# Attention, routed experts and shared network on one core: stages one and three laid out anew, no ring of row buffers in stage two

## Chip, cores and metric

One core of one Trainium2 chip runs the kernel. The metric is the device time of one launch in microseconds (us). TensorE (PE), VectorE (DVE), ScalarE (ACT), GpSimd (POOL) and SyncE (SP) run side by side and meet at semaphores.

## Reference

The input x is 4 x 1024 x 256, float32. It is normalised per row, and two branches read the result:

```python
xn = layernorm(x)
q, k, v, u = (heads(xn @ W) for W in (Wq, Wk, Wv, Wu))   # 16 heads of 16
kv = sum over the sequence of (relu(k) / 4).T @ v        # 16 x 16 per head
a = relu(q) / 4 @ kv
s = (a / rms(a) * silu(u)) @ Wo
```

The second branch is a mixture of 16 experts with the best 4 of 16 by softmax of xn @ gate_w.T, each expert silu(xn @ g.T) * (xn @ u.T) @ w2.T with an inner width of 176, and a shared network of the same form with an inner width of 704, times sigmoid(xn @ sgate_w.T). The result is x + s * silu(shared + routed).

## The kernel before

The kernel has three blocks, one behind the other; a block begins when all engines have ended the one before.

Matrix products that must be nearly exact in float32 are made of three products in the faster type float32r, of high and low parts: hi*hi, hi*lo, lo*hi. So each operand is first split: ScalarE (or GpSimd) writes the high part, VectorE (or GpSimd) subtracts it from the whole.

**`attention`.** Four sequences, a batch each (`Fori` over b), 1024 tokens in four units of 256. For a unit VectorE normalises (`normalise`), TensorE transposes, ScalarE and VectorE split (`xs_hi`, `xs_lo`), TensorE makes k and v, u with the router's logits, q, and the sums kv (L572 to L604). SyncE writes the normalised rows to HBM (`xnd`, L271), loads the next x (L273), and copies both parts into `xT_hi` and `xT_lo` (L276, L277), which hold all tokens for the last block. The tail of a batch follows: the best four experts of each token, their ranks by small products (`ranks`), head outputs (L629), squares, `inverse_norms`, transposes, `head_out` (L640). `deal` gives each token its four rows in `xg`, a buffer in HBM with a range for each expert. SyncE reads the batch's rows back (`xrow`, L288), and GpSimd writes them there with 32 indirect DMAs of 128 rows (L313). After the last batch VectorE makes the tables of tiles (`tile_tables`), SyncE writes zero rows behind each expert's last (L296), and the first expert's weights are split.

**`routed_experts`.** The rows of each expert are worked through in tiles of 256; here there are 71. Tile numbers and row numbers are read at run time. SyncE's loop (L901) loads tile g + 4 into one of four buffers (`ring`, L908), and stores the result of tile g to `yg` (L914). VectorE copies a buffer into `rows` (L1037), TensorE transposes it (L1074), ScalarE and VectorE split it (L989, L1042). `Ffn.up` makes three groups of six products, the transposes of tile g + 1 between the first and the second; then `down` of tile g - 1 (L727). ScalarE writes `y` (L997) behind the two high parts of the next tile (L739, L748). GpSimd splits the next expert's weights (L829, L834), and between experts one of four pieces of the shared network's weights (`shared_piece`, L956, L961).

**`shared_and_finish`.** Eight units of 512 tokens, six steps each: `up` makes gate and up products of 128 inner columns (L1339), ScalarE applies silu, VectorE multiplies and splits, `down` adds into the output's banks (L1349). GpSimd gathers four routed rows for each token (L1188), eight indirect DMAs for a tile of 256 tokens, 128 in all, into two buffers `ye`. ScalarE starts the weighted sum (`begin`, L1209), VectorE adds the other three (`add`, L1270), then the shared part (`total`, L1281); silu, times s, plus x (`gated`, `product`, `result`), and SyncE stores (L1173).

The order on each engine is written out by hand. The loop of SyncE in the routed stage, cut:

```python
with sp.Fori(0, tiles) as g:
    sp.wait_ge(copied, g + 1)
    row = sp.value_load(route["tile_row"][0:1, bass.ds(g + RING, 1)], ...)
    sp.wait_ge(landed, g * 16 + 16 * RING)
    sp.dma_start(ring[...g % RING...], xg[bass.ds(row, T), :]...)
    sp.wait_ge(y_ready, g + 2)
    sp.wait_ge(stored, g * 16 + 32)
    sp.dma_start(yg[bass.ds(g * T, T), :]..., y[...g % 2...])
```

## Time and profile before

| | |
|---|---|
| median of 3 runs | 790.53 us (788.91 to 792.53) |
| profiled execution, its own time | 789.88 us |
| its span, first to last instruction | 788.2 us |
| PE busy | 664.5 us, 84% |
| DVE busy | 538.4 us, 68% |
| ACT busy | 357.9 us, 45% |
| POOL busy | 383.0 us, 49% |
| DMA | 125.31 MB, mean 159 GB/s |
| mean granted clock of TensorE | 0.940 of full speed |

All rows come from the profiled execution. A time in a timeline is counted from the start of the span: start, duration, engine, line of the kernel, operation, output <- input, and in square brackets how long the engine was idle before it and what released it. PE is the matmul, DMA a transfer; SPq is SyncE's queue, on which an issue has a duration of its own. A window lists busy us and, in parentheses, the number of instructions for PE, weight loads (PEld), DVE, ACT and POOL, then the granted clock as a share of full speed, the share of time in which the DMA engines were busy, and GB/s. A busy time of PE is modelled, since its matmuls overlap.

### The profile page before, as it was taken

To read this page: it belongs to the slowest core of one execution; us is meant where nothing else is said; L and a number is where in the kernel's file an instruction comes from. 1 tells how busy PE (TensorE), PEld (TensorE's weight loads), DVE (VectorE), ACT (ScalarE), POOL (GpSimd) and SP (SyncE) were. 2 spreads that over 40 slices of the span, in tenths; PEclk is the share of its full clock that TensorE was granted. 3 is DMA by queue.
4 is the path that set the end of the run, shared out by engine and by line. 5 is a ranking of instruction groups with operands and counts; after the bars stand their busy time and mean duration, and the time that the engine had idled before them with its cause. 6 is when DMAs were issued, how large, how long until landed. Compare 5 with 4: busy or idle time off the path is not lost. (4 is left out here: it accounts for less than half of the span.)

```text
span 788.2 us, 18640 instructions
## 1 busy us (share of the span) xinstructions
PE 664.5 (84%) x4520; PEld 604.7 (77%) x4521; DVE 538.4 (68%) x1542; ACT 357.9 (45%) x822; POOL 383.0 (49%) x466
## 2 busy tenths in 40 slices
PE   3969969968960089898999989999969999999994
PEld 2957947857850089898999989999958888888883
DVE  5685695684786257878766766777634777676776
ACT  3436426426431045555555555565533344334342
POOL 0027547457366426666333333345026766666761
PEclk9989989979985579999999999999989999999997
DMA  5453844835755344655544545554443543445532
GB/s 175 150 185 128 270 157 155 268 128 168 250 199 201 139 129 155 192 185 194 187 155 151 166 142 164 166 157 129 134 146 87 154 128 109 132 138 143 150 113 78
DMA packets 95453, 125.31 MB, mean 159 GB/s; under 512 B 9264, under 2 KB 84400, under 8 KB 95280
## 3 DMA queue, kind: packets, MB, share of 16 engines
q1 hardware_dynamic: 80384, 78.82, 31.0%
q0 software_dynamic: 15024, 46.02, 18.7%
q8 instruction: 13, 0.21, 0.1%
q14 instruction: 32, 0.26, 0.1%
HBM read 64.25 MB, written 52.17 MB: 148 GB/s over the span
## 5 line engine op out<-in xcount | busy, mean ns | idle before, releaser
L313 POOL DMA_INDIRECT xg<-w_raw,row_b x128 | 128.8, 1006 | 135.9 <-issue 91.8
L1188 POOL DMA_INDIRECT ye<-yg,row x128 | 129.9, 1015 | 92.1 <-issue 38.5
L829 POOL CAST w_hi<-w_raw 128x256 fp32r<-128x256 f32 x75 | 32.8, 480 | 143.5 <-PE e_psD L727 139.5
L1074 PE MATMUL e_psX<-ident,rows 128*128 128x128 f32 x288 | 45.3, 281 | 46.7 <-DVE rows L1057 38.4
L739 ACT CAST e_hm_s<-e_hm 64x256 fp32r<-64x256 f32 x71 | 28.8, 406 | 102.8 <-PE e_psD L727 102.8
L1074 PEld LDWEIGHTS e_psX<-ident,rows 128*128 128x128 f32 x288 | 33.0, 142 | 50.6 <-DVE rows L1057 38.8
L1224 ACT CAST h_hi<-h 128x512 fp32r<-128x512 f32 (+1 forms) x48 | 29.8, 620 | 74.2 <-DVE h L1251 68.1
L834 POOL TENSOR_TENSOR w_lo<-w_raw,w_hi 128x256 fp32r<-128x256 f32 (+1 forms) x75 | 60.3, 837 | 1.2
L1042 DVE TENSOR_TENSOR x_lo<-e_psX,x_hi 128x512 f32 (+1 forms) x72 | 49.8, 692 | 11.7 <-ACT x_hi L989 9.5
L753 DVE TENSOR_TENSOR e_hm<-e_psM,e_sgm 64x256 f32<-64x256 f32 x71 | 30.3, 426 | 33.1 <-ACT e_sgm L734 30.0
L758 DVE TENSOR_TENSOR e_hm_s<-e_hm,e_hm_s 64x256 fp32r<-64x256 f32 x71 | 37.2, 524 | 20.2 <-ACT e_hm_s L739 19.0
L713 PE MATMUL e_psM<-x_hi,w_hi 128*128 x142 | 43.3, 305 | 8.9 <-issue 6.2
L1037 DVE COPY rows<-ring 128x512 f32 (+1 forms) x72 | 37.7, 523 | 18.2 <-DMA ring<-xg 18.2
L989 ACT CAST x_hi<-e_psX 128x512 f32 (+1 forms) x72 | 41.8, 581 | 16.3 <-PE e_psX L1074 14.8
L1251 DVE TENSOR_TENSOR h<-s_psU,sg 128x512 f32<-128x512 f32 x40 | 27.6, 691 | 30.9 <-PE s_psU L1339 24.5
L713 PE MATMUL e_psG<-x_hi,w_hi 128*128 x142 | 46.1, 325 | 0.0
L1259 DVE TENSOR_TENSOR h_lo<-h,h_hi 128x512 fp32r<-128x512 f32 x40 | 27.6, 690 | 22.7 <-ACT h_hi L1224 22.7
L1339 PE MATMUL s_psG<-xT_hi,wsh_hi 128*128 128x512 f32 x96 | 38.6, 402 | 4.9 <-PEq L888 4.9
L727 PE MATMUL e_psD<-w_hi,e_hm_s 128*128 128x256 f32 x142 | 40.7, 287 | 2.3 <-DVE e_h_lo L769 2.3
L997 ACT COPY y<-e_psD 128x512 f32 x71 | 40.8, 575 | 2.0 <-PE e_psD L727 2.0
L769 DVE TENSOR_TENSOR e_h_lo<-e_h,e_h_hi 128x256 fp32r<-128x256 f32 x71 | 39.3, 554 | 2.2
L713 PE MATMUL e_psM<-x_lo,w_hi 128*128 x142 | 40.7, 287 | 0.0
(208 smaller groups left out, 2322.3 us busy)
## 6 DMA issues: line engine op xcount, KB each, us to landing
ring<-xg SPq DMA_DIRECT2D x75, 256.0 KB, 2.7
yg<-y SPq DMA_DIRECT2D x71, 256.0 KB, 2.2
w_raw<-wffn POOLq DMA_DIRECT2D x19, 640.0 KB, 4.7
xin<-x SPq DMA_DIRECT2D x18, 256.0 KB, 3.3
xnd<-xn SPq DMA_DIRECT2D x16, 256.0 KB, 2.2
xT_hi<-xs_hi SPq DMA_DIRECT2D x16, 256.0 KB, 2.9
xT_lo<-xs_lo SPq DMA_DIRECT2D x16, 256.0 KB, 3.3
yg<-zero SPq DMA_DIRECT2D x16, 256.0 KB, 3.1
```

The costliest lines, as they stand in the source:

```text
L313: nc.gpsimd.indirect_dma_start(xg, bass.IndirectOffsetOnAxis(ap=row_b[:, t, k:k + 1].bitcast(mybir.dt.uint32), axis=0), xrow[:, t, :], Non ...
L713: last = nc.tensor.matmul(pair[:, self.bank(r)], w[:, cols], xx(k), start=i == 0, stop=i == 5)
L727: last = nc.tensor.matmul(out[s], h[:, at], w[:, d], start=first and i == 0, stop=last_of_sum and i == len(ops) - 1)
L769: nc.vector.tensor_tensor(self.h0_lo[:, self.half(b)], self.h0[:, :], f32(self.h0_hi[:, self.half(b)]), ALU.subtract).then_inc(self.hl_rea ...
L834: last = nc.gpsimd.tensor_tensor(w_lo[0:rows, c:c + H], raw[0:rows, c:c + H], f32(w_hi[0:rows, c:c + H]), ALU.subtract)
L989: nc.scalar.copy(x_hi[:, :, bass.ds((g % 2) * T, T)], psX[:, :].rearrange("p (k t) -> p k t", k=KC)).then_inc(xh_ready, 1)
L997: nc.scalar.copy(y[:, bass.ds(g % 2, 1), :].rearrange("p o n -> p (o n)"), psD[:, :]).then_inc(y_ready, 1)
L1037: nc.vector.tensor_copy(rows[:, :, :], ring[:, bass.ds(g % RING, 1)].rearrange("p o s h -> p (o s) h")).then_inc(copied, 1)
L1042: nc.vector.tensor_tensor(x_lo[:, :, cols], psX[:, :].rearrange("p (k t) -> p k t", k=KC), f32(x_hi[:, :, cols]), ALU.subtract).then_inc(x ...
L1074: last = nc.tensor.transpose(psX[:, k * T + s * P:k * T + (s + 1) * P], rows[:, s, k * P:(k + 1) * P], ident[:, :])
L1188: nc.gpsimd.indirect_dma_start(ye[:, p, s, k, :], None, yg, bass.IndirectOffsetOnAxis(ap=row4[:, m * S + s, k:k + 1].bitcast(mybir.dt.uint ...
L1339: last = nc.tensor.matmul(ring[q % RING][:, :], a[:, w], xx[:, k, cols], start=i == 0, stop=i == 5)
```

## The change

- The `attention` block is written out for its four batches instead of looped. All four units' x and transposed parts of a batch stay in SBUF (`xin`, `xs_hi`, `xs_lo`), all statistics are taken ahead, and their reciprocal roots are joined with those of the head norms. The normalised rows stay in SBUF (`xn0`, `xn1`, two batches) and are dealt from there; `xnd` and its read are gone. `deal` comes at the start of the tail.
- The shared network's weights are loaded and split in this block (GpSimd), and its six steps for the last 512 tokens of each batch stand between the steps of the batch's tail. Its results are kept in `sh_out`. The split parts of the first 512 tokens go to HBM (`xsd`). Head outputs, squares and transposes are made for two token groups at a time, in one bank.
- `chosen_rows` moves from the start of the routed block to the end of this one.
- In `routed_experts` the ring is gone: rows go from HBM straight into `rows`, which TensorE transposes; SyncE's turn is now the load of tile g + 3, then the store of tile g. The pieces of shared weights leave GpSimd's loop, and the experts' weights are in plain order.
- `shared_and_finish` makes the other four units of 512 tokens, from `xsd`, with 24 steps spread over 16 tiles; the gathers have three buffers. Tiles whose shared part is in `sh_out` take it from there.

```diff
+        xsd = nc.dram_tensor("xsd", (NB, 2, P, KC, TS), F32, kind="Internal").ap()
...
+        sh_out = sb("sh_out", [P, NB * ST, H], F32, top)
...
+                def load_x(n):
+                    sp.dma_start(xin[:, n % UB], x_v[n]).then_inc(x_in[n % UB], 16)
...
+                for i in range(SHARED):
+                    size = min(SPIECE, NB * ST * H - i * SPIECE)
+                    sp.dma_start(wsh_raw[:, i * SPIECE:i * SPIECE + size], wffn[E + i][:, 0:size]).then_inc(wsh_in, 16)
+                sp.dma_start(sg[:, 0, 0:H], wffn[E + SHARED - 1][:, SPIECE - H:SPIECE]).then_inc(wsh_in, 16)
+                sp.dma_start(wo_sb[:, :], wo).then_inc(s_w, 16)
                 sp.wait_ge(consts_set, 1)
...
-                        sp.wait_ge(xs_ready, n + 1)
-                        sp.dma_start(f32(xT_hi[:, :, bass.ds(n * T, T)]), f32(xs_hi[:, p])).then_inc(x_copied[p], 16)
-                        sp.dma_start(f32(xT_lo[:, :, bass.ds(n * T, T)]), f32(xs_lo[:, p])).then_inc(x_copied[p], 16)
...
-                    sp.wait_ge(rows_free, b + 1)
-                    sp.sem_inc(sp_passed, 1)
-                    sp.dma_start(xrow, xnd[bass.ds(b * (TB * P), TB * P), :].rearrange("(t p) h -> p t h", p=P)).then_inc(row_in, 16)
...
+                for b in range(NB):
+                    def next_x(u):
+                        n = b * UB + u
+                        if n + UB < NUNIT:
+                            sp.wait_ge(xn_ready, n + 1)
+                            load_x(n + UB)
+                    next_x(0)
+                    next_x(1)
+                    sp.wait_ge(xs_ready, b * UB + 2)
+                    sp.dma_start(xsd[b, 0], f32(xs_hi[:, :, 0:TS])).then_inc(spilled, 16)
+                    sp.dma_start(xsd[b, 1], f32(xs_lo[:, :, 0:TS])).then_inc(spilled, 16)
...
+                    for i in range(b * CLEAR // NB, (b + 1) * CLEAR // NB):
+                        sp.dma_start(yg[(MINTILE + i) * T:(MINTILE + i + 1) * T, :].rearrange("(s p) h -> p s h", p=P),
+                                     zero[:, :, :]).then_inc(cleared, 16)
...
                 sp.wait_ge(counts_ready, NB)
...
+                sp.wait_ge(o_ps, NB * PAIRS)
+                sp.dma_start(w0_raw, wffn[0]).then_inc(w0_in, 16)
...
+                pool.wait_ge(wsh_in, 16 * (SHARED + 1))
+                pool.wait_ge(w_done, 1)
+                for c in range(0, SW, H):
+                    last = nc.gpsimd.tensor_copy(wsh_hi[:, c:c + H], raw(c))
+                last.then_inc(wsh_high, 1)
+                pool.wait_ge(wsh_high, 1)
+                for c in range(0, SW, H):
+                    rows = P if c < SW - H else HALF
+                    last = nc.gpsimd.tensor_tensor(wsh_lo[0:rows, c:c + H], raw(c)[0:rows, :], f32(wsh_hi[0:rows, c:c + H]), ALU.subtract)
...
+                for b in range(NB):
                     pool.wait_ge(rows_ready, b + 1)
...
                         for k in range(TOPK):
                             nc.gpsimd.indirect_dma_start(
                                 xg, bass.IndirectOffsetOnAxis(ap=row_b[:, t, k:k + 1].bitcast(mybir.dt.uint32), axis=0),
-                                xrow[:, t, :], None).then_inc(dealt, 16)
-                    pool.wait_ge(dealt, b * DEAL + DEAL)
+                                xn[b % 2][:, t, :], None).then_inc(dealt, 16)
...
+                def shared_out(b):
+                    act.wait_ge(down_ps, (b + 1) * STEPS)
+                    for i in range(2):
+                        last = nc.scalar.copy(sh_out[:, b * ST + i * S:b * ST + (i + 1) * S, :].rearrange("p t h -> p (t h)"),
+                                              psD[i][:, :])
+                    last.then_inc(sh_ready, 1)
...
+                def statistics(n):
+                    dve.wait_ge(x_in[n % UB], 16 * (n // UB + 1))
+                    t = n % UB * S
                     for s in range(S):
...
+                def deal(b):
+                    dve.wait_ge(rank_ps, b + 1)
...
+                    if b:
+                        dve.wait_ge(rows_free, b)
+                    nc.vector.tensor_scalar(row_b[:, :, :], slot8[:, :, 0:TOPK], 1.0, None, ALU.subtract).then_inc(rows_ready, 1)
...
+                def inverse_norms(b, g, between):
+                    half = slice(g * NSQ // 2, (g + 1) * NSQ // 2)
+                    dve.wait_ge(p_done, b * PAIRS + (g + 1) * PAIRS // 2)
+                    link(nc.vector.tensor_scalar(ms[:, half], ms[:, half], 1.0 / HEAD, 1e-24, ALU.mult, ALU.max))
+                    inverse(slice(half.start, half.stop + (TB if g and b < NB - 1 else 0)), between)
...
+                nc.vector.tensor_copy(wp_hi[:, :, CL:CL + NG], wp_lo[:, :, CL:CL + NG]).then_inc(w_done, 1)
+                for n in range(1, UB):
+                    statistics(n)
+                inverse(slice(NSQ + S, NSQ + TB))
                 dve.wait_ge(s_w, 80)
-                link(nc.vector.tensor_tensor(route["count"][:, :], before[:, :], ebase[:, :], ALU.subtract))
-                link(tile_tables(nc, link, start, ebase, route, tmp))
+                nc.vector.tensor_copy(before[:, :], ebase[:, :])
+                nc.vector.tensor_copy(tri[:, :], tri_f[:, :])
+                for b in range(NB):
+                    n, i, q = b * UB, b * PAIRS, b * STEPS
...
+                    logits(n + 3)
+                    choose(b)
+                    if more:
+                        statistics(n + UB + 3)
+                    keep_heads(b)
+                    deal(b)
+                    hidden(q)
+                    low(q)
+                    mean_square(i)
+                    hidden(q + 1)
+                    low(q + 1)
+                    mean_square(i + 1)
+                    inverse_norms(b, 0, lambda k: hidden(q + 2) if k == 5 else low(q + 2) if k == 10 else None)
+                    mean_square(i + 2)
+                    hidden(q + 3)
+                    normed(i)
+                    low(q + 3)
+                    normed(i + 1)
+                    mean_square(i + 3)
+                    inverse_norms(b, 1, lambda k: hidden(q + 4) if k == 5 else low(q + 4) if k == 10 else None)
+                    normed(i + 2)
+                    normed(i + 3)
+                    if more:
+                        normalise(n + UB)
+                    hidden(q + 5)
+                    low(q + 5)
+                    if more:
+                        low_x(n + UB)
+                    else:
+                        link(nc.vector.tensor_tensor(route["count"][:, :], before[:, :], ebase[:, :], ALU.subtract))
+                        link(tile_tables(nc, link, start, ebase, route, tmp))
+                routing_weights(NB - 1)
+                link(chosen_rows(nc, link, route, moved, there))
...
+                def up(q):
+                    b, j = q // STEPS, q % STEPS
+                    outs = ((psG, j * P, gate_ps), (psU, (SCH + j) * P, up_ps)) if j < SCH else ((psG, 2 * SCH * P, gate_ps),)
+                    for bank, c, made in outs:
+                        if j == 0 and bank is psG:
+                            pe.wait_ge(q_ready, (b + 1) * UB)
+                        elif j == 0:
...
+                            pe.wait_ge(sg_ready, q)
+                        else:
+                            pe.wait_ge(h_made, q)
...
+                for b in range(NB):
...
+                    gates(n + 2)
...
+                    queries(n + 3)
+                    key_value_sums(n + 3)
+                    if b == 0:
+                        pe.wait_ge(s_w, 80)
+                    ranks(b)
+                    if b == 0:
+                        pe.wait_ge(wsh_ready, 1)
+                    up(q)
+                    outputs(i)
+                    up(q + 1)
+                    down(q)
+                    outputs(i + 1)
+                    up(q + 2)
+                    down(q + 1)
+                    outputs(i + 2)
+                    up(q + 3)
+                    down(q + 2)
+                    outputs(i + 3)
+                    up(q + 4)
+                    turn(i)
+                    down(q + 3)
+                    head_out(i)
+                    turn(i + 1)
+                    up(q + 5)
+                    head_out(i + 1)
+                    down(q + 4)
+                    turn(i + 2)
+                    down(q + 5)
+                    head_out(i + 2)
+                    turn(i + 3)
+                    if b < NB - 1:
+                        transpose_x(n + UB)
+                    head_out(i + 3)
...
-                def load(g, slot):
+                def load(g):
                     row = sp.value_load(route["tile_row"][0:1, bass.ds(g, 1)], min_val=0, max_val=E * CAP - T)
-                    sp.dma_start(ring[:, slot], xg[bass.ds(row, T), :].rearrange("(s p) h -> p s h", p=P)).then_inc(landed, 16)
-                for g in range(RING):
-                    load(g, g)
-                    sp.wait_ge(landed, 16 * (g + 1))
-                tiles = sp.value_load(route["first"][0:1, E:E + 1], min_val=1, max_val=NTILE - 4)
-                with sp.Fori(0, tiles) as g:
-                    sp.wait_ge(copied, g + 1)
+                    sp.wait_ge(xT_ps, g)
                     sp.sem_inc(passed["sp"], 1)
-                    row = sp.value_load(route["tile_row"][0:1, bass.ds(g + RING, 1)], min_val=0, max_val=E * CAP - T)
-                    sp.wait_ge(landed, g * 16 + 16 * RING)
-                    sp.sem_inc(passed["sp"], 1)
-                    sp.dma_start(ring[:, bass.ds(g % RING, 1)].rearrange("p o s h -> p (o s) h"),
-                                 xg[bass.ds(row, T), :].rearrange("(s p) h -> p s h", p=P)).then_inc(landed, 16)
+                    sp.dma_start(rows[:, :, :], xg[bass.ds(row, T), :].rearrange("(s p) h -> p s h", p=P)).then_inc(landed, 16)
+                def store(g):
                     sp.wait_ge(y_ready, g + 2)
                     sp.sem_inc(passed["sp"], 1)
                     sp.wait_ge(stored, g * 16 + 32)
                     sp.sem_inc(passed["sp"], 1)
                     sp.dma_start(yg[bass.ds(g * T, T), :].rearrange("(s p) h -> p s h", p=P),
                                  y[:, bass.ds(g % 2, 1)].rearrange("p o (s h) -> p (o s) h", s=S)).then_inc(stored, 16)
-                sp.wait_ge(landed, tiles * 16 + 16 * RING)
+                for g in range(LAG):
+                    load(g)
+                tiles = sp.value_load(route["first"][0:1, E:E + 1], min_val=E, max_val=NTILE - 4)
+                with sp.Fori(0, tiles - (LAG - 1)) as g:
+                    load(g + LAG)
+                    store(g)
+                for i in range(LAG - 1):
+                    store(tiles - (LAG - 1) + i)
+                sp.wait_ge(landed, tiles * 16 + 16)
                 sp.sem_inc(passed["sp"], 1)
                 sp.wait_ge(stored, tiles * 16 + 32)
                 sp.sem_inc(passed["sp"], 1)
...
-                    copy_rows(g + 2)
...
-                link(chosen_rows(nc, link, route, moved, there))
-                dve.wait_ge(landed, 16)
...
-                    pe.wait_ge(copied, g + 1)
+                    pe.wait_ge(landed, g * 16 + 16)
...
+        def blocks(m):
+            if m < 2:
+                return range(m * 3, m * 3 + 3)
+            return range(min(NQ, STEPS + (m - 2) * 3 // 2), min(NQ, STEPS + (m - 1) * 3 // 2))
...
+                    if m < NB - 1:
+                        load_late(m + 1)
                     sp.wait_ge(yo_ready, m + 1)
...
+                def total(m):
+                    dve.wait_ge(f_added, added(m))
+                    if late(m):
+                        dve.wait_ge(down_ps, (m // 4 + 1) * STEPS)
...
+                        t = tile_of(m) + s
+                        if late(m):
+                            of = psD[m // 4 % 2][m % 4 - HU][:, s * H:(s + 1) * H]
+                        else:
+                            of = sh_out[:, m // 4 * ST + m % 4 * S + s, :]
```

Functions that keep their bodies but lose their loop variable, declarations of buffers and semaphores, and the host's reordering of weights are left out.

## Rows read from the trace of the kernel before

**Rows 1.** Windows by stage, all engines: busy time (count), clock, DMA share, GB/s.

```profile
68.50:124.20 55.70, 46.39 (x296) 40.34 (x296) 39.65 (x187) 25.56 (x62) 31.98 (x33) 0.94 0.58 189
237.00:270.00 33.00, 0.00 (x0) 0.00 (x0) 13.06 (x36) 3.63 (x6) 20.77 (x21) 0.54 0.44 151
270.00:584.00 314.00, 284.60 (x2276) 274.97 (x2276) 221.01 (x465) 169.12 (x428) 123.22 (x202) 0.97 0.50 162
584.00:788.20 204.20, 190.43 (x1072) 165.52 (x1072) 137.76 (x256) 81.67 (x145) 129.86 (x128) 0.97 0.42 124
```

**Rows 2.** Timeline of POOL, attention stage: first deals and the next block.

```profile
108.05 0.97 POOL L313 DMA_INDIRECT xg<-w_raw,row_b  x1 [14.27 <-DVE row_b L502]
...
163.59 0.97 POOL L313 DMA_INDIRECT xg<-w_raw,row_b  x1 [14.28 <-DVE row_b L502]
...
269.52 0.31 POOL L926 MEMSET w_lo<- 64x256 f32 x1 [3.29 <-POOLq L246]
```

**Rows 3.** Timeline of DVE at the end of the attention stage.

```profile
238.99 0.28 DVE L516 TENSOR_REDUCE den<-prob 128x8 f32<-128x128 f32 x1 [3.91 <-ACT gate L363]
...
252.54 0.41 DVE L823 TENSOR_TENSOR w_lo<-q_sb,w_hi 64x256 fp32r<-64x256 f32 x1
269.87 0.43 DVE L809 TENSOR_SCALAR y<-slot 128x512 f32<-128x512 f32 x1 [16.92 <-PEq L246]
...
274.62 0.43 DVE L1057 COPY rows<-ring 128x512 f32<-128x512 f32 x1
```

**Rows 4.** Timelines of PE and then ACT, early tiles of the routed stage.

```profile
287.35 0.28 PE L713 MATMUL e_psM<-x_hi,w_hi 128*128 x1
...
288.09 0.66 PE L1074 MATMUL e_psX<-ident,rows 128*128 128x128 f32 x4
...
291.21 0.28 PE L713 MATMUL e_psM<-x_hi,w_hi 128*128 x1
...
291.47 0.41 ACT L739 CAST e_hm_s<-e_hm 64x256 fp32r<-64x256 f32 x1 [1.52 <-PE e_psD L727]
```

**Rows 5.** Timelines of ACT and then SP, a later tile of that stage.

```profile
394.58 0.41 ACT L739 CAST e_hm_s<-e_hm 64x256 fp32r<-64x256 f32 x1 [1.51 <-PE e_psD L727]
...
395.19 0.58 ACT L997 COPY y<-e_psD 128x512 f32 x1
...
396.29 0.39 SPq L914 DMA_DIRECT2D yg<-y  x1
398.48 0.38 SPq L908 DMA_DIRECT2D ring<-xg  x1
```

**Rows 6.** The tile `ring`: its copies, VectorE's waits (us, times), its loads.

```profile
L1037 DVE COPY rows<-ring x72: 415/427/1352, 278.1 to 575.8; 128x512 f32 x71, 128x512 f32<-128x512 f32 x1
...
  DMA ring<-xg: 18.2, 15
...
DMA to landing us min/median/max: 2.5/2.7/5.3
```

**Rows 7.** Windows as in rows 1, a stretch with pauses of PE.

```profile
332.00:336.00 4.00, 2.77 (x23) 2.55 (x22) 2.92 (x7) 1.49 (x4) 2.21 (x4) 1.00 0.66 174
```

**Rows 8.** Timeline of POOL in the last stage: gathers.

```profile
584.84 1.02 POOL L1188 DMA_INDIRECT ye<-yg,row  x1 [33.29 <-POOLq L888]
...
604.59 0.95 POOL L1188 DMA_INDIRECT ye<-yg,row  x1 [0.30 <-issue]
607.96 0.94 POOL L1188 DMA_INDIRECT ye<-yg,row  x1 [2.42 <-ACT f L1209]
...
751.10 0.95 POOL L1188 DMA_INDIRECT ye<-yg,row  x1 [3.28 <-ACT f L1209]
```

**Rows 9.** The page's costliest groups: busy, mean ns, idle before and its releaser.

```profile
L1188 POOL DMA_INDIRECT ye<-yg,row x128 | 129.9, 1015 | 92.1 <-issue 38.5
...
L834 POOL TENSOR_TENSOR w_lo<-w_raw,w_hi 128x256 fp32r<-128x256 f32 (+1 forms) x75 | 60.3, 837 | 1.2
```

**Rows 10.** The chain of waits that ended last: start, us, what.

```profile
772.55 2.67 DMA ye<-yg,row
```

More of the change, by code:

```diff
@@ new lines, in turn @@
+                def turn(i):
+                    pe.wait_ge(at_ready, i + 1)
+                    if i % PAIRS:
+                        pe.wait_ge(aT_ready, i)
+                    else:
+                        pe.wait_ge(rank_read, i // PAIRS + 1)
+                    for s in range(2):
+                        for k in range(KC):
+                            last = nc.tensor.transpose(psT[:, (s * KC + k) * P:(s * KC + k + 1) * P],
+                                                       u_sb[:, i % PAIRS * 2 + s, k * P:(k + 1) * P], ident[:, :])
+                    last.then_inc(aT_ps, 1)
@@ new lines, in head_out @@
+                def head_out(i):
+                    pe.wait_ge(aT_ready, i + 1)
+                    if i % PAIRS:
+                        pe.wait_ge(s_done, i)
+                    else:
+                        pe.wait_ge(unit_out, (i // PAIRS + 1) * UB)
+                    for s in range(2):
+                        for k in range(KC):
+                            last = nc.tensor.matmul(psW[:, s * H:(s + 1) * H], aT[:, s, k], wo_sb[:, k * H:(k + 1) * H],
+                                                    start=k == 0, stop=k == KC - 1)
+                    last.then_inc(s_ps, 1)
@@ new lines, in down, with part @@
+                def down(q):
+                    b, j = q // STEPS, q % STEPS
+                    d = slice(SD + j * H, SD + (j + 1) * H)
+                    def part(a, w, s, start, stop):
+                        return nc.tensor.matmul(psD[s // S][:, (s % S) * H:(s % S + 1) * H], a[:, q % 2, s * P:(s + 1) * P], w[:, d],
+                                                start=start, stop=stop)
+                    if j == 0:
+                        pe.wait_ge(kv_ready, (b + 1) * UB * S)
+                        pe.wait_ge(kvb_ready, b + 1)
+                    pe.wait_ge(hi_ready, q + 1)
+                    if j == SCH:
+                        pe.wait_ge(lo_ready, q + 1)
+                    for s in range(ST):
+                        part(h_hi, wsh_hi, s, j == 0 and s % S == 0, False)
+                    for s in range(ST):
+                        last = part(h_hi, wsh_lo, s, False, j == SCH and s % S == S - 1)
+                    if j < SCH:
+                        pe.wait_ge(lo_ready, q + 1)
+                        for s in range(ST):
+                            last = part(h_lo, wsh_hi, s, False, False)
+                    last.then_inc(down_ps, 1)
@@ L846, in routed_experts @@
         y = sb("y", [P, 2, S * H], F32, ctx)
-        moved, there = (y[:, i, :].rearrange("p (t e) -> p t e", e=E) for i in range(2))
         ffn = Ffn("e_", sb, psum, sem, ctx, 1)
@@ L1367, in _ @@
                 up(0)
-                for q in range(1, NU * STEPS):
+                for q in range(1, NQ):
                     up(q)
                     down(q - 1)
-                down(NU * STEPS - 1)
+                down(NQ - 1)
 def kernel(**inputs):
```

915 lines of the change are left out of this document (474 added, 441 removed).

## The prediction

> **What bounds the kernel now.** I read the stages first, then in each the engine that sets the pace, then the waits on it. The windows cut the run at the stage borders [rows 1]: attention and routing to about 270 us, the routed stage to 584, shared units and finish to the end. One attention batch (68.5 to 124.2) has TensorE busy 46.4 of 55.7 us; from 237 to 270 it is idle. The routed stage is 284.6 of 314 busy, the last 190.4 of 204.2. So TensorE bounds all three, except for the hole before 270.
>
> The hole is GpSimd's. A batch is dealt to HBM by 32 indirect writes; the deals of two batches begin 55.5 us apart, and the last block ends 3.3 us behind its last write, at 269.5 [rows 2]. VectorE ends its part (weights of the router, tile tables, low half of w0) at 253.0, and behind the border still needs 269.9 to 274.6 for `chosen_rows` [rows 3].
>
> In the routed stage 72 row copies go from 278.1 to 575.8, so a tile takes 297.7/71 = 4.19 us; VectorE waited 15 times, 18.2 us in all, for rows to land [rows 6]. Rows are hardly early even with a ring of four. That is where the change cuts, so I take this stage as a loop of waits.
>
> **The routed stage.** I follow one tile. TensorE starts the four transposes of the next tile at 288.09, then gate, up and the down product of the tile before; ScalarE's high part, which waits for that down product, starts at 291.47, 3.38 us later, and the next up at 291.21 [rows 4]. ScalarE then makes high, high, y: from 394.58 to 395.77 is 1.19 us. SyncE issues the store at 396.29, 0.52 after y; it takes 0.39; the load of a later tile is issued at 398.48, 1.80 behind that (loop branch, reading the row number, address sums) [rows 5]. A load lands 2.7 us after issue at the median, 2.5 to 5.3 [rows 6]. From transposes through store and load to landed rows: 3.38 + 1.19 + 0.52 + 0.39 + 1.80 + 2.7 = 9.98 us.
>
> Today the load behind the store of tile g is that of g + 5, and the loop closes over three tiles (with the 0.43 us copy, some 10.5/3 = 3.5 us a tile), under TensorE's own 3.86, the step from one up (287.35) to the next [rows 4]. After the change SyncE's turn is load(g + 3), store(g), so the load behind store(g) is that of g + 4, into the only buffer. down(g), and so y(g), stands behind the transposes of g + 2. So transposes(g + 2), down(g), y(g), store(g), load(g + 4), transposes(g + 4): 10.0 us for two tiles, 5.0 a tile. The other loop through the single buffer (landing 2.7, transposes about 0.5, issue about 0.4) is 3.6 us and doesn't bind.
>
> Late landings: the 18.2 us of waits today come from landings well above the median. In the new loop nothing hides them but the other of two interleaved chains; half of 18 to 25 us over 71 tiles is 0.15. I take 5.15. Below, the bound is 4.75 (landing 2.5, a turn 0.3 shorter because one wait fewer stands in it); above, 5.4 (all the lateness paid). 71 x (5.15 - 4.19) = **+68 us**, bounds +40 and +86. What goes: 72 copies on VectorE, which is no bound, so nothing, and if it were hidden by nothing it would be 31 us; the four shared pieces leave GpSimd, which waited there for TensorE, so nothing. Pauses at expert borders fall into TensorE's new 1.2 us of slack; they are in the 4.19.
>
> Clock: in 332 to 336 TensorE was busy 2.77 of 4 us and kept the full granted clock [rows 7]; the new loop leaves it busy 3.86 of 5.15, 75%, with pauses of some 1.3 us. I take the full clock. The Trainium skill, "Trainium Kernel Development and Optimization", Best Practices, speaks against this change: double-buffer, so that transfers overlap compute. [...]
>
> **The attention stage.** Each batch tail gains the shared network for 512 tokens. Its price stands in the last stage, where TensorE bounds and every second gather group waits for such a unit: (751.10 - 607.96)/6 = 23.9 us [rows 8]. TensorE per batch: 46.4 + 23.9 = 70.3. From it goes the part of the old tail that ran at a lower clock (the window's mean is 0.94; some 2 us), and to it come waits in the new order (1 to 3 us, an estimate: table loads of ScalarE at the batch border, VectorE's fuller tail). I take 69.5, bounds 66 and 74. The second batch began at 68.5, so the first, one step of 55.5 earlier, at 13. TensorE's end: 13 + 4 x 69.5 = 291, before about 237.
>
> What covers the rest: the last deal now starts behind the ranks, ahead of the shared steps. It stood 108.05 - 68.5 = 39.6 us into the batch with four mean squares ahead of it; now about 33. It lasts 32 x 1.315 = 42 (price below). 221.5 + 33 + 42 + 3.3 = 299.8. VectorE: its last low half in the batch ends some 5.5 us ahead of TensorE, at 285.5 (an estimate: two output products and a few short steps stand behind it), then router weights, tables and split, 252.95 - 238.99 = 13.96 us, and `chosen_rows`, 4.7, moved here [rows 3]: 304.2. So VectorE ends the stage, near 305 against 269.5. The move saves about 1 us behind the border, where rows are now waited for instead. One wait more stands at the start: VectorE waits for wo, queued last, ahead of the second unit's rows; +1.5 (below). Net **+36**, bounds +20 (batch 66) and +55 (batch 74).
>
> Priced at nothing: the round trip of xn through HBM and the copies into xT, which ran beside TensorE; the unrolled loops; the split of wproj, worth about 2 us to the first product and given back by three statistics ahead of the second unit. The shared weights are split on GpSimd in batch 0: 17 casts and 17 subtractions, at most 34 x 0.84 = 28.6 us [rows 9]. With some 4.6 MB queued up to them they land at about 20 us (an estimate; at the 189 GB/s of the busiest window of [rows 1] it would be 26; 17 to 30), so they are ready by 41 to 58 and wanted at about 47. I take 0; the bound, 10, is inside the range. wo, at the same place in the queue, is wanted at 19.5: 1.5, bound 10. SyncE's 16 tail writes and the load of w0 stand ahead of VectorE's split and are done by about 290.
>
> **The last stage.** TensorE's work halves (4 x 23.9 = 96 us). The 128 gathers remain: 1.015 us each [rows 9] and 0.30 between two, as ahead of 604.59 [rows 8], so 1.315, and the last starts 127 x 1.315 = 167 us behind the first (584.84 now). With three buffers a group waits for the tile three back, done about 12 us earlier, so no wait is left. It lands 2.7 after its start; then begin, six adds, two totals, silu, product, result, store: 9 us, against 788.2 - 775.2 = 13.0 now, where four totals and two tiles stood last [rows 10]. 584.8 + 167 + 2.7 + 9 = 763.5, **-24.7**; I take -23 for a pause or two. Bounds -27 and -10 (if TensorE, working in bursts, falls to half clock it needs 192 us).
>
> **Sum.** The profiled execution took 789.9 us, 1.7 more than its span and 0.6 under the median of 790.5. 789.9 + 36 + 68 - 23 = 870.9; I say 871, against 790.5.
>
> **Rivals.**
> 1. SyncE's turn is no loop: reading the row number overlaps other work, and rows come in time. For it: landing plus transposes alone fit in 3.6 us. Against: the 1.80 us from store to load stand in the trace, and none of it can start before the store's own wait ends. Then the stage keeps 4.19 or wins its waits (-8): 789.9 + 36 - 8 - 23 = 795.
> 2. Faster: as 1, and the shared steps fill TensorE's gaps wholly; a batch of 64 gives 36 - 22 = +14, so 789.9 + 14 - 8 - 23 = 773. It decides when rows land within about 4.6 us after TensorE begins the up behind down(g); my sum has them at 6.6. Against: both must hold.
> 3. The loop binds but is shorter: landings of 2.5 and a turn of 1.3 give 4.6 a tile, +29, so 832.
> 4. TensorE's clock falls in the routed stage, since it now waits in every tile. Its 3.86 at most doubles: 7.7 a tile, 71 x 3.5 = +249, some 1050; half of the time so, 950. Against: work without pauses brings the clock back, and [rows 7]. The Trainium skill, "TensorE: Matmul & The Clock Gate", HAM oscillation, describes such a loop, cooled anew in every tile by its wait for a transfer; the window from 332 on doesn't show it here.
>
> **Chances.** Forecast (840 to 890) 0.76; rival 1 0.08; rival 2 0.05; rival 3 (822 to 840) 0.06; rival 4, or above 890 otherwise, 0.05. The range 824 to 890 leaves out rivals 1, 2 and 4. This kernel's runs lie within 0.3% of their median, and 0.5% is about what can be told from no change. Faster 0.06 (rival 2, a part of 1), same 0.04, slower 0.90.
>
> **What would show it.** Routed stage: transposes about 5.1 us apart, TensorE waiting about 1 us for DMA rows ahead of most of them, full clock, 360 to 370 us from the first to the last. Attention: batches of 69 to 70 us, the next block at about 306, VectorE last. Last stage: gathers back to back, about 178 us in all. Wrong would be transposes less than 4.3 us apart, or batches under 64 us.

## The result and the profile after

The changed kernel takes 860.03 us, the median of 4 runs (853.52 to 862.36), against 791.10 (788.91 to 792.53) for the kernel before: a ratio of 1.086, 95% interval 1.083 to 1.089. Slower, as predicted, and 11 us under the 871 that I named. The profiled execution took 860.49 with a span of 858.6.

The stages first. The rows are windows of the changed kernel, columns as in [rows 1]: one batch of attention, the routed stage, two stretches of it, the last stage.

```profile
48.71:114.48 65.77, 65.33 (x427) 59.04 (x426) 39.30 (x138) 30.49 (x63) 32.49 (x32) 1.00 0.33 113
296.00:664.00 368.00, 291.47 (x2233) 276.29 (x2234) 171.39 (x349) 170.18 (x418) 95.07 (x166) 0.96 0.40 126
380.00:440.00 60.00, 47.34 (x345) 45.23 (x344) 26.59 (x55) 26.54 (x66) 14.71 (x26) 0.92 0.43 129
440.00:460.00 20.00, 16.52 (x134) 15.94 (x133) 9.86 (x20) 9.54 (x24) 6.57 (x11) 0.99 0.33 105
664.00:858.60 194.60, 115.06 (x581) 98.01 (x579) 109.46 (x215) 55.67 (x107) 131.19 (x128) 0.79 0.52 156
```

TensorE fills the batch at the full clock (2.4 GHz), where it filled 46.4 of 55.7 us before [rows 1]. In the routed stage it works as long as before (291 against 285 us) in 54 us more time. In the last it is busy for 115 of 195 us.

The routed stage hangs on its row buffer. The rows are the tile `rows` of the changed kernel: its transposes and loads, what they waited for and who (us, times), and the landing.

```profile
L1279 PE MATMUL e_psX<-ident,rows x288: 270/273/476, 303.2 to 665.4; 128*128 128x128 f32 x144
...
L1144 SPq DMA_DIRECT2D rows<-xg x72: 372/383/420, 297.4 to 662.3; - x72
...
  DMA rows<-xg: 182.3, 110
...
  PE e_psX L1279: 84.9, 51
...
DMA to landing us min/median/max: 2.5/2.7/5.8
```

The same transposes in the kernel before, from its tile `rows`:

```profile
L1074 PE MATMUL e_psX<-ident,rows x288: 270/272/475, 275.1 to 573.4; 128*128 128x128 f32 x144
```

From first to last transposes: 362.2 us against 298.3, so 5.10 a tile against 4.20. Where VectorE waited 15 times for rows [rows 6], TensorE now waits ahead of 51 of the 72 tiles: 22.1 of the 84.9 us are the wait for the first rows, the other 62.8 stand in the loop. The landing has not changed; only its place has.

One pass of the loop, in timelines of TensorE, ScalarE and SyncE of the changed kernel, in this order:

```profile
442.40 0.60 PE L1279 MATMUL e_psX<-ident,rows 128*128 128x128 f32 x4
448.24 0.66 PE L1279 MATMUL e_psX<-ident,rows 128*128 128x128 f32 x4 [1.59 <-DMA rows<-xg]
452.09 0.61 PE L1279 MATMUL e_psX<-ident,rows 128*128 128x128 f32 x4
457.88 0.66 PE L1279 MATMUL e_psX<-ident,rows 128*128 128x128 f32 x4 [1.82 <-DMA rows<-xg]
...
446.35 0.57 ACT L1222 COPY y<-e_psD 128x512 f32 x1
...
447.45 0.40 SPq L1151 DMA_DIRECT2D yg<-y  x1
449.32 0.39 SPq L1144 DMA_DIRECT2D rows<-xg  x1
```

Transposes at 442.40, y done at 446.92 (4.52 later), store issued 0.53 behind it, 0.40 for the issue, the load 1.47 behind that, the next but one transposes at 452.09, 2.77 after the load: 9.69 us for two tiles. The other chain, from 448.24 to 457.88, took 9.64, and it is the one that sets the pace here: its transposes wait for their rows (1.59 and 1.82 us), while those at 442.40 and 452.09 show no wait, with rows that land just ahead of them (449.32 + 2.7 = 452.0). So the gaps alternate: 5.84, 3.85, 5.79, the short one being TensorE's own step.

The border of attention, in GpSimd's and VectorE's timelines (first deals of three batches, the 18th deal of the last one, last deal, next block; the end of the last split). It answers to [rows 2, 3].

```profile
48.71 1.17 POOL L335 DMA_INDIRECT xg<-xn,row_b  x1 [13.07 <-DVE row_b L539]
...
114.48 0.96 POOL L335 DMA_INDIRECT xg<-w_raw,row_b  x1 [23.85 <-DVE row_b L539]
...
246.05 0.96 POOL L335 DMA_INDIRECT xg<-w_raw,row_b  x1 [23.86 <-DVE row_b L539]
...
271.76 0.98 POOL L335 DMA_INDIRECT xg<-w_raw,row_b  x1 [3.35 <-issue]
...
291.96 0.97 POOL L335 DMA_INDIRECT xg<-w_raw,row_b  x1 [0.30 <-issue]
296.08 0.31 POOL L1172 MEMSET w_lo<- 64x256 f32 x1 [3.15 <-POOLq L259]
...
293.92 0.41 DVE L1074 TENSOR_TENSOR w_lo<-q_sb,w_hi 64x256 fp32r<-64x256 f32 x1
```

The last deal ends at 292.93, its block 3.15 later. VectorE ended at 294.33, and the block did not wait for it: the step behind the last deal took as long where VectorE had ended 16 us earlier (3.29 [rows 2, 3]). So GpSimd still ends the stage, but by 1.8 us only.

The last stage, in GpSimd's timeline: first and last gather, answering to [rows 8].

```profile
675.89 1.04 POOL L1413 DMA_INDIRECT ye<-yg,row  x1 [40.31 <-POOLq L1135]
...
844.84 0.94 POOL L1413 DMA_INDIRECT ye<-yg,row  x1 [0.30 <-issue]
```

From the chain of waits that ended last, answering to [rows 10]: the landing of that gather, and VectorE ahead of the last group's sums.

```profile
844.84 2.81 DMA ye<-yg,row
...
849.12 0.70 DVE fg L1507
...
849.85 0.69 DVE w_raw L1515
850.54 0.46 DVE f L1487 x2
```

169.0 us for 128 gathers back to back, 2.8 to land, 11.0 to the end.

The balance, cut at first and last transposes: 303.2 - 275.1 = +28.1 ahead of the routed stage, 362.2 - 298.3 = +63.9 in it, 193.2 - 214.8 = -21.6 behind it; together 70.4, the two spans' difference.

### The profile page after: what moved, and what is told of

Its sections match the earlier page's. It is cut to its first block and busy times, and to the rows that moved or that the text cites. A ratio compares the mean times of both kernels' runs of the same rounds, so it can differ in the third digit from the quotient of the medians.

```text
span 858.6 us, 16860 instructions
## 1 busy us (share of the span) xinstructions
PE 672.0 (78%) x4516; PEld 613.3 (71%) x4517; DVE 463.5 (54%) x1211; ACT 351.7 (41%) x777; POOL 377.3 (44%) x464
## 5 line engine op out<-in xcount | busy, mean ns | idle before, releaser
L1279 PE MATMUL e_psX<-ident,rows 128*128 128x128 f32 x288 | 48.5, 293 | 85.3 <-DMA rows<-xg 84.9
L335 POOL DMA_INDIRECT xg<-w_raw,row_b x64 | 66.9, 1045 | 69.6 <-DVE row_b L539 47.7
L335 POOL DMA_INDIRECT xg<-xn,row_b x64 | 65.0, 1015 | 55.8 <-DVE row_b L539 36.9
L1214 ACT CAST x_hi<-e_psX 128x512 f32 (+1 forms) x72 | 41.9, 582 | 71.7 <-PE e_psX L1279 70.9
L1085 POOL TENSOR_TENSOR w_lo<-w_raw,w_hi 128x256 fp32r<-128x256 f32 (+1 forms) x75 | 54.6, 759 | 1.2
L1553 PE MATMUL s_psD<-wsh_hi,h_hi 128*128 128x256 f32 x96 | 19.3, 330 | 39.2 <-ACT h_hi L1449 39.2
L1553 PEld LDWEIGHTS s_psD<-wsh_hi,h_hi 128*128 128x128 f32 x96 | 16.2, 222 | 44.7 <-ACT h_hi L1449 42.2
L1449 ACT CAST h_hi<-h 128x512 fp32r<-128x512 f32 (+1 forms) x24 | 14.9, 619 | 69.7 <-DVE h L1469 65.9
L964 PE MATMUL e_psU<-x_hi,w_hi 128*128 x142 | 41.7, 294 | 0.0
L964 PE MATMUL e_psG<-x_hi,w_lo 128*128 x142 | 41.7, 293 | 0.0
L964 PE MATMUL e_psU<-x_lo,w_hi 128*128 x142 | 41.7, 293 | 0.0
L964 PE MATMUL e_psU<-x_hi,w_lo 128*128 x142 | 41.6, 293 | 0.0
```

The source lines that it names most:

```text
L335: nc.gpsimd.indirect_dma_start(xg, bass.IndirectOffsetOnAxis(ap=row_b[:, t, k:k + 1].bitcast(mybir.dt.uint32), axis=0), xn[b % 2][:, t, :] ...
L964: last = nc.tensor.matmul(pair[:, self.bank(r)], w[:, cols], xx(k), start=i == 0, stop=i == 5)
L1085: last = nc.gpsimd.tensor_tensor(w_lo[0:rows, c:c + H], raw[0:rows, c:c + H], f32(w_hi[0:rows, c:c + H]), ALU.subtract)
L1214: nc.scalar.copy(x_hi[:, :, bass.ds((g % 2) * T, T)], psX[:, :].rearrange("p (k t) -> p k t", k=KC)).then_inc(xh_ready, 1)
L1279: last = nc.tensor.transpose(psX[:, k * T + s * P:k * T + (s + 1) * P], rows[:, s, k * P:(k + 1) * P], ident[:, :])
L1553: return nc.tensor.matmul(psD[b % 2][s // S][:, (s % S) * H:(s % S + 1) * H], a[:, q % 2, s * P:(s + 1) * P], w[:, d], start=start, stop=stop)
```

## Experiments

**Loads one tile further ahead.** The loop is made to close over three tiles; the buffer stays single, and one load more than needed is issued.

```
-        LAG = 3
+        LAG = 4
...
-                with sp.Fori(0, tiles - (LAG - 1)) as g:
+                with sp.Fori(0, tiles - 2) as g:
                     load(g + LAG)
                     store(g)
...
```

> The changed kernel with the row loads one more tile ahead of the stores in SyncE's order: load(g+4), store(g) in place of load(g+3), store(g). The row buffer stays single, the stores and the result buffers stay as they are; one more load than needed is issued at the end. Theory 1, the loop transposes(g+2), down(g), y(g), store(g), load(g+4), transposes(g+4) sets the pace: the loop now spans three tiles (9.7/3 = 3.2 us a tile), so the tile goes back to what TensorE and the single buffer need, 4.1 to 4.4 us against 5.10; 71 tiles x 0.75 to 1.0 = 53 to 71 us less, 790 to 807. Rival A, the single row buffer (load after the last transposes, 2.7 us of landing, transposes again) with its late landings of up to 5.8 us keeps the pace: at least 4.9 us a tile, 845 to 860. Rival B, the store itself or TensorE's lower clock between 380 and 500 us: no change, 858 to 862.

788.22 us, ratio to before 0.995 (0.993 to 0.997). The tile `rows` in its trace:

```profile
L1279 PE MATMUL e_psX<-ident,rows x288: 270/273/473, 301.1 to 594.7; 128*128 128x128 f32 x144
...
  DMA rows<-xg: 58.4, 25
...
  PE e_psX L1279: 27.8, 12
...
DMA to landing us min/median/max: 2.5/2.7/5.5
```

4.13 us a tile; one more tile of lead gives back 72 us, a little more than expected (788.2, where 790 to 807 was put). The order of SyncE's two commands was the whole loss of the routed stage, and rivals A and B fall: one row buffer is enough. The Trainium skill, "Trainium Kernel Development and Optimization", Best Practices, asks for double buffers so that transfers overlap compute; here the overlap is there without a second row buffer, since the transfer runs beside the rest of the tile's products (4.13 us a tile with one buffer, 4.20 with the ring before). The buffer's own loop is close below, though. The timelines of TensorE and of SyncE:

```profile
443.36 0.60 PE L1279 MATMUL e_psX<-ident,rows 128*128 128x128 f32 x4
447.15 0.62 PE L1279 MATMUL e_psX<-ident,rows 128*128 128x128 f32 x4
...
444.20 0.39 SPq L1144 DMA_DIRECT2D rows<-xg  x1
```

The load goes out 0.84 after the start of the transposes that free the buffer, and with 2.7 us to land the loop is 3.54 us, where I had put 3.6. The next transposes come 3.79 behind the ones before and show no wait for rows, so that step is TensorE's own; the buffer's loop lies some 0.25 under it.

**The other way: loads only two tiles ahead.** `LAG = 3` becomes `LAG = 2`, nothing else.

> The changed kernel with one constant turned the other way: the loads only two tiles ahead, load(g+2), store(g). Theory 1, the loop transposes, down, result copy, store, load, landing of 9.65 us (two tiles of the changed kernel took 9.64 and 9.69) now closes over one tile instead of two: 9.0 to 9.7 us a tile, 860 + 71 x 3.9 to 4.6 = 1137 to 1187. Rival, the single row buffer or the landing sets the pace, whatever the order: below 900.

1308.9 us (one run). The direction is the theory's, the size is beyond it (1137 to 1187): 11.4 us a tile. A window of its trace:

```profile
400.00:450.00 50.00, 25.67 (x133) 24.86 (x134) 9.68 (x20) 9.87 (x24) 6.16 (x11) 0.70 0.19 60
```

One pass in the timelines of TensorE, ScalarE and SyncE:

```profile
449.04 1.11 PE L1279 MATMUL e_psX<-ident,rows 128*128 128x128 f32 x4 [5.58 <-DMA rows<-xg]
460.51 1.11 PE L1279 MATMUL e_psX<-ident,rows 128*128 128x128 f32 x4 [5.67 <-DMA rows<-xg]
...
454.84 0.57 ACT L1222 COPY y<-e_psD 128x512 f32 x1
...
455.93 0.40 SPq L1151 DMA_DIRECT2D yg<-y  x1
457.81 0.39 SPq L1144 DMA_DIRECT2D rows<-xg  x1
```

From transposes to y done it is now 6.37 us, not 4.52; the rest (0.52, 0.40, 1.48, 2.70) is what it was. TensorE waits 5.6 us in every tile, its clock is granted at 0.70 in that window, and four transposes take 1.11 us, not 0.60. What the loop has gained, 1.8 us, is all in the part with TensorE's products, at the lower clock: TensorE is part of the loop, and its slower matmuls lengthen it. This is my rival 4, at a longer pause than the change itself has. The Trainium skill, "TensorE: Matmul & The Clock Gate", HAM oscillation, describes such a loop: a wait for a transfer in every tile, and each tile's products starting again at the lower clock. This trace agrees (0.70, a mean of the levels 1.2 and 2.4 GHz).

**The parts alone.** The kernel before with only its ring and copy removed, in the changed kernel's order:

```
-        ring = sb("ring", [P, RING, S, H], F32, ctx)
+        LAG = 3
...
+                    load(g + LAG)
+                    store(g)
...
-                    copy_rows(g + 2)
...
-                    pe.wait_ge(copied, g + 1)
+                    pe.wait_ge(landed, g * 16 + 16)
```

> The kernel before with the routed stage's ring of row buffers and its copy taken out, and the changed kernel's order load(g+3), store(g) put in; first and last stage as before. If the parts add up as the balance of the two traces says (+26.6 first stage, +1.5 start, +63.8 routed stage, -0.9, -20.7 last stage), this kernel is 791 + 64 = 855 (845 to 862), its tile 5.1 us. Rival, the routed stage became slower for what the new first stage leaves behind (the weights, the clock, the transfers of that kernel) and not for its own order: 800 to 830.

And the reverse of that edit in the changed kernel, so that its ring is back:

> The changed kernel with the ring of four row buffers and VectorE's copy put back into the routed stage, all else as changed. Additive theory: 860 - 64 = 796 (790 to 806), tile 4.2 us. Rival (the new stages cost the routed stage something whatever its row buffers): 815 or more.

856.57 us, ratio 1.083 (1.078 to 1.088), and 794.52, ratio 1.003 (1.001 to 1.006). The routed part costs 65.1 in the old surroundings and 860.0 - 794.5 = 65.5 in the new: it adds, whatever stages stand around it. The new first and last stage together cost 3 us. TensorE's transposes in the first of the two:

```profile
L1061 PE MATMUL e_psX<-ident,rows x288: 270/273/477, 276.2 to 640.6; 128*128 128x128 f32 x144
```

5.13 us a tile, in a kernel whose first stage is the old one.

**Is a ring worth anything once the order is right?** The kernel before, ring out and loads four ahead.

> The kernel before with only its routed stage changed: ring and copy out, and loads four tiles ahead of the stores in SyncE's order. Theory: removing the ring is by itself a small gain once the order is right (788.2 against 794.5 with the ring put back), so 791.5 - 6 = 785 (782 to 788). Rival, the gain of that pair came from the new first stage's surroundings: 790 to 793.

790.42 us, ratio 1.000 (0.998 to 1.002): no gain, as the rival said. The pair in the new surroundings differs by 6.3 us, but hardly in the tile (4.14 with the ring, 4.13 without). Its first transposes start at 304.1 against 301.1: 2.0 us of that stand in the first stage, which is the same in both (next block at 296.27 against 294.26), and 1.0 comes with the copy that the first rows now pass through; 2.0 more stand in the last stage. So ring and copy bought nothing and cost nothing in the old kernel, and my 6 us were not a property of the ring.

**What the shared steps cost a batch.** The kernel leaves out the steps of the last two batches altogether, so half of `sh_out` is never computed, and only its times are read. The edit shown for `up` stands in `down`, `silu`, `high`, `hidden` and `low` too:

```
+    SB = 2
...
                 def up(q):
+                    if q >= SB * STEPS:
+                        return
```

> The changed kernel with the shared steps in the tails of the first two batches only; those of batches 2 and 3 are left out, so that half of sh_out is never computed. Inside one run it compares batches with and without them. Theory 1, TensorE fills a batch with the steps and chains of waits set one without: batches 0 and 1 take 65.8 us with TensorE busy 65.3; without, the batch falls to some 55.5 as in the kernel before, with TensorE busy 44 to 47, so the steps bring 19 to 21 us of TensorE's work and 10 to 11 of time. Rival, the batch without the steps is shorter than before's (the old batches had transfers and waits that are gone too): 50 or less, so that the steps cost 15 or more. Next block about 20 us earlier by the first, 30 or more by the rival.

849.46 us (one run). Windows of the batch without the steps and of the start of its tail:

```profile
180.40:235.20 54.80, 46.02 (x292) 41.01 (x292) 27.54 (x107) 22.29 (x48) 31.78 (x32) 0.91 0.33 116
180.40:188.00 7.60, 3.42 (x16) 2.83 (x16) 5.12 (x17) 1.20 (x2) 5.84 (x6) 0.64 0.26 90
```

54.8 us in place of 65.8: the steps cost 11.0, though they bring 19.3 us of TensorE's time. Without them TensorE waits in the tail and its clock falls, to a mean of 0.64 in the first 7.6 us. But two batches without steps gave back 10.6 us, not 22, and the next block came 11.2 earlier, where I expected 20. The timeline of GpSimd says why:

```profile
180.42 0.97 POOL L336 DMA_INDIRECT xg<-xn,row_b  x1 [23.84 <-DVE row_b L546]
...
235.24 0.97 POOL L336 DMA_INDIRECT xg<-w_raw,row_b  x1 [13.60 <-DVE row_b L546]
...
284.93 0.31 POOL L1187 MEMSET w_lo<- 64x256 f32 x1 [3.16 <-POOLq L260]
```

From the last batch's first deal to the next block it is 49.7 us without the steps and 50.0 with them. In that batch the 32 deals cover the tail, if narrowly: VectorE, which has the steps to do too, ended 1.8 us ahead of the block in the changed kernel and 0.5 ahead in the one with loads four ahead. So the change paid at three borders, not in four batches.

**Putting the shared work where it is free.** From the kernel with loads four ahead: steps only in the tails of the batches in `SHB`, the other units in the last stage, whose token groups are reordered so that each late one follows its unit. Again `up` stands for all six:

```
+SHB = (0, 3)
...
                 def up(q):
                     b, j = q // STEPS, q % STEPS
+                    if b not in SHB:
+                        return
+                    q = rank(b) * STEPS + j
```

> The kernel with loads one tile further ahead (788.2), with the shared steps in the tails of batches 0 and 3 only; the last stage does the six other units, four late inputs buffered, token groups reordered so that each unit is due after it can be done. Theory: each border between batches costs 11.0 where the tail has steps, and the last batch's steps cost nothing since its deals end later anyway, so two borders give back 22; the last stage stays bound by its 128 gathers (six units are 6 x 23.9 = 143 us of TensorE against 168), 766 (762 to 772). Rival, the last stage's groups now wait for their units (as in the kernel before) and pay 10 or more of it back: 776 to 786.

> The same with the shared steps in the tail of batch 3 alone: seven units in the last stage. Theory: three borders give back 33; the last stage is bound by TensorE and gathers alike, 7 x 23.9 + 13 = 180 against 182.7 now: 757 (753 to 765). Rival, the alternation of two result banks and the gathers' queue collide, 10 us or more on top: 767 to 775. Rival, the tail of batch 3 does cost what the others cost: not told apart here, but then both f kernels miss alike.

> The same with the steps left out of batch 2's tail alone: five units in the last stage. Theory: one border less, 788.2 - 11 = 777 (775 to 780). With f1 and f2 it gives the price of a border three times over; if the steps cost a constant elsewhere and not at the borders, the three kernels would lie at other distances than 11 us.

> As the kernel with the steps in the tails of batches 0 and 3, but in batches 1 and 3. There the two borders without steps took 59.1 and 57.0 us in place of 54.8, with TensorE's clock granted at 0.83 and 0.88 in place of 0.91. If the fall of the clock belongs to two borders without steps that follow one with them, it goes here (border, steps, border): 54.8, 65.8, 54.8, and 769 to 773; if it comes and goes by itself, 773 to 778.

| steps in the tails of | units in the last stage | median, us | ratio to before (95%) |
|---|---|---|---|
| 0, 1, 3 | 5 | 778.86 | 0.986 (0.984 to 0.989) |
| 0, 3 | 6 | 775.72 | 0.981 (0.979 to 0.984) |
| 1, 3 | 6 | 774.13 | 0.979 (0.975 to 0.984) |
| 3 | 7 | 780.22 | 0.987 (0.981 to 0.993) |

All four beat both kernels, the best the kernel before by some 2%; it and the next are not told apart. The border's price held: steps only in batch 3 give three borders of 54.7 us (first deals at 47.05, 101.74, 156.52, 211.27), and 48.4 from there to the next block. Two of my expectations missed. With seven units (757 expected, and 775 was the end of the rival's range) the last stage took 205.1 us. A window of it in that kernel:

```profile
571.50:776.60 205.10, 170.76 (x938) 146.20 (x938) 130.18 (x244) 71.00 (x133) 128.02 (x128) 0.93 0.51 159
```

TensorE needs 170.8/7 = 24.4 us a unit, but its last product comes at 762, 26.6 us a unit behind the first (575.4), and the last two groups stand behind that. I had taken 23.9 from the stage before, whose gate and up products rotate over three banks each where these have two; whether that is the cause was not tried. And with borders 1 and 2 bare (steps in 0 and 3, 766 expected, 775.7 measured) the two batches took 59.1 and 57.0 us, not 54.8, at clocks of 0.83 and 0.88: 6.5 us. Another 5.1 stand in the last stage, 197.5 us from the last transposes to the end against 192.4 in the kernel with loads four ahead: the rival of that expectation, in part. Windows of the kernel with steps in batches 1 and 3, a bare batch, one with steps, a bare one:

```profile
48.62:105.51 56.89, 48.73 (x292) 42.99 (x293) 31.82 (x126) 21.96 (x48) 32.57 (x32) 0.88 0.38 130
105.51:171.29 65.78, 64.54 (x427) 58.35 (x426) 39.68 (x139) 30.94 (x63) 32.55 (x32) 1.00 0.37 128
171.29:228.23 56.94, 48.74 (x292) 42.99 (x293) 27.69 (x106) 21.96 (x48) 31.58 (x32) 0.88 0.32 112
```

The same 292 matmuls took 56.9 us at 0.88 and 54.8 at 0.91 in other kernels. With 774.1 us the kernel lies in the range named for a clock that comes and goes by itself (773 to 778). The order of bare and filled batches doesn't explain it: here the first bare one has no filled one ahead of it. Each kernel was profiled once, and within one profile the bare batches were nearly alike (0.91 three times, 0.88 twice, 0.83 and 0.88); what sets it off I can't say.

## Why the prediction held, and where its terms were off

| term | predicted | measured |
|---|---|---|
| ahead of the routed stage | +36 (+20 to +55) | +28.1 |
| routed stage | +68 (+40 to +86) | +63.9 |
| last stage | -23 (-27 to -10) | -21.6 |

**The loop.** Right in path and in order, shown from both sides: 11.4, 5.10 and 4.13 us a tile for loads two, three and four ahead. I priced it at 9.98, it took 9.69 and 9.64. The mis-sized term is the turn between the store's issue and the load, 1.47 and not 1.80; that is the 0.3 that I had put into the lower bound and not into the value. The 1.80 had been read from a turn with one wait more. The rest agree to 0.1: 4.57 for transposes to y (4.52), 0.52 (0.53), 0.39 (0.40), 2.7 (2.77). The 5.10 a tile hold 0.27 more than these two passes (4.83), for which I had 0.15: late landings, the lower clock and borders between experts together, not told apart. Rivals 1, 2 and 3 fall with this.

**The clock in the routed stage.** I took it as full. It was 0.92 from 380 to 440 and 0.99 from 440 to 460, 0.96 in the mean against 0.97 before [rows 1], so rival 4 was there in a small part. Ahead of the dips at 388, 399 and 437 us TensorE had waited 1.7 to 2.4 us for rows; but waits of 2.2 and 3.0 us at 342.6 and 602.7 had no dip behind them, so what set the dips off stays open. Their cost is inside the 0.27 and I did not separate it.

**The batch.** The step that failed in size is 46.4 + 23.9 - 2 + 1..3 = 69.5 where 65.8 was measured, just under my lower bound of 66. Both terms were taken at a clock under the full one. Busy time times granted clock gives the work at full clock (an estimate): a batch without the steps 46.0 x 0.91 = 41.9, a unit in the last stage 115.1 x 0.79/4 = 22.7, and in the kernel with seven units 170.8 x 0.93/7 = 22.7. 41.9 + 22.7 = 64.6 against the 65.3 measured, at 1.00. The rows before give it nearly as well: 46.39 x 0.94 = 43.6 and 190.43 x 0.97/8 = 23.1, together 66.7. So the part of the old tail at a lower clock was worth 3 to 4 us and not 2, the unit 22.7 to 23.1 and not 23.9, and of the 1 to 3 us of new waits 0.4 came.

**Who ends the stage.** I said VectorE, near 305; GpSimd's deals end it, at 296. My estimate of the deals themselves, 299.8, was nearer, but partly by luck. Three batches of 3.7 us were too much; against that the first deal came 2.7 later than I had it (48.7, not 46), and the time from the last batch's first deal to the next block was 50.0 us and not 45.3. I had priced the deals like the gathers, at 1.315 us each; most took 1.27, but a pause of 3.35 stood ahead of the 18th (271.76), as in the kernel before (3.28). VectorE came 9.9 early, not four times 3.7, since TensorE's last product ended at 281.2, 5 us behind 13 + 4 x 65.8. The real rule is shorter: three borders of 10.3 us (65.8 - 55.5), less 3.8 since the first deal came earlier (48.7; 55.5 ahead of 108.05 is 52.5 [rows 2]), give +27 at the next block, measured +26.6 (296.1 against 269.5).

**The border.** Predicted 1 us less, measured 1.5 more: 7.15 us from the block to the first transposes (296.08 to 303.23), 5.6 before. `chosen_rows` is gone from there, but the first rows, issued at 297.4, took 5.8 us to land, the longest of all, and stood bare. Moving work off a border saves nothing where a transfer stands beside it.

**The last stage.** Gathers back to back, as said: 169.0 us from first to last (167), 2.8 to land, and a tail of 11.0 where I had 9. What I had left out is the group before: its product and result (849.12 to 850.54) stand on VectorE ahead of the last group's sums, and its silu ahead of them. TensorE worked in bursts at a clock of 0.79 and it cost nothing: 115 us of 195.

**Priced at nothing, and so it was**: the shared weights' split (its last instruction at 35.3, the first deals at 48.7) and VectorE's 72 copies, hidden beside TensorE. The xn round trip was not tried alone. The wait for wo, for which I had 1.5 us, did not show; the first deal came 3.8 us earlier than before.

## What to carry to other kernels

When a queue issues both loads and stores, write down what each command waits for and close the loop: its length divided by the number of tiles it spans is a floor on the tile, and one more tile of lead lowers that floor without a byte of memory. A number of buffers says nothing by itself; here one buffer with the right order matched a ring of four. It could, because the transposes empty it in 0.6 us, and the split parts behind them (`x_hi`, `x_lo`) have two halves. Before adding two busy times, bring both to the same clock, and ask for each stage which engine's chain is last there: work put under that chain (here the deals of the last batch) is free as long as it fits, and the same work at other borders cost 11 us each.

## What the hardware showed that I had not expected

- TensorE's clock rose with the load: filling a batch's tail with the shared steps took it from 0.91 to 1.00. The steps' 22.7 us of work (the estimate above) added 19.3 us of busy time, since the rest now ran at the full clock, and 11.0 of time, since some 8 of them fell into what had been idle (8.8 us in a batch without the steps, 0.4 with them).
- A loop through TensorE lengthens itself: with 5.6 us of wait in every tile the granted clock was 0.70 (400 to 450 us) and the loop grew from 9.7 to 11.5 us.
- GpSimd paused for 3.35 us ahead of the 18th of the last batch's 32 indirect writes, and for 3.28 at the same place in the kernel before, with nothing in the trace that it waited for; 0.30 stands between most of them.
- Identical stretches of one batch ran at 0.91 in some kernels and at 0.83 to 0.88 in others (54.8 against 56.9 to 59.1 us), with the same matmuls and no difference that I could find.
- Landing at the median was 2.7 or 2.8 us with loads two, three or four tiles ahead and with a ring; only the longest varied (4.8 to 7.5).
